# A layernorm's reciprocal root computed on 128 columns instead of 512, in a fused RWKV, attention and MoE kernel

## The edit

The variance matmul is cut in four: each quarter of the 512 columns goes through its own group of 32 columns of the TensorE array, with a weight of 32 columns, and lands on its own 32 partitions of the same 128 columns of the bank. ln_rstd then works on 128 columns: one logarithm, and two exponentials. The second of them has a bias of -1000 on the odd partitions, so it is zero there. A new VectorE step (ln_parts) subtracts the second from the first into a float32r tile: even partitions then hold the low half of the root, odd ones the high half. A new TensorE step (ln_spread), four float32r matmuls with constant weights that select two rows each, adds the halves and spreads them to all partitions and the 512 columns. The selecting weights are copied once at the start (setup_select). The two tiles of loaded tokens become one, so load n waits until chunk n-1's tokens are used instead of chunk n-2's. The map of matmul results to banks (HOME) and the lists of all five engines are new; ScalarE's list changes tables 65 times counting the first load, where it had 67. Cut to its core:

```diff
-        xtok = [sb(f"xtok_{i}", [128, TILES + 1, C]) for i in range(2)]
+        xtok = sb("xtok", [128, TILES + 1, C])
...
         sqr = {s: sb("sqr_" + s, [128, N]) for s in "cahe"}
-        
+        log_v, r_hi = (
+            {s: sqr[s][:, 128 * i:128 * i + 128].bitcast(dt) for s in "cahe"}
+            for i, dt in enumerate((F32, F32R)))
+        r_parts = {s: sb("r_parts_" + s, [128, 128], F32R)[:, :] for s in "cahe"}
+        select = sb("select", [128, TILES, 128], F32R)
+
...
-                after(sp, s_norm, n - 1)
-                after(sp, s_z, n - 1)
-                after(sp, s_xT, n - 1)
+                after(sp, s_norm, n)
+                after(sp, s_z, n)
+                after(sp, s_xT, n)
                 for half in range(2):
                     row = TC * half
                     if n < NCH - 1:
-                        sp.dma_start(xtok[n % 2][row:row + TC, 0:TILES, :], x_rows[half, cols(1, n)]).then_inc(s_x[n % 2], 16)
+                        sp.dma_start(xtok[row:row + TC, 0:TILES, :], x_rows[half, cols(1, n)]).then_inc(s_x, 16)
                     else:
-                        sp.dma_start(xtok[n % 2][row:row + TC - 1, 0:TILES, :], x_rows[half, T - TC + 1:T]).then_inc(s_x[n % 2], 16)
-                        sp.dma_start(xtok[n % 2][row + TC - 1:row + TC, 0:TILES, :], x_rows[half, 0:1]).then_inc(s_x[n % 2], 16)
+                        sp.dma_start(xtok[row:row + TC - 1, 0:TILES, :], x_rows[half, T - TC + 1:T]).then_inc(s_x, 16)
+                        sp.dma_start(xtok[row + TC - 1:row + TC, 0:TILES, :], x_rows[half, 0:1]).then_inc(s_x, 16)
...
-            load_x(1); load_x(2); load_x(3); load_x(4); load_x(5); load_x(6); load_x(7); store(0); store(1)
+            load_x(1); load_x(2); load_x(3); load_x(4); load_x(5); load_x(6); store(0); load_x(7); store(1)
...
-            tm_bm(0); tm_kcarry(0); tm_am(0); tm_dcarry(0); tm_bb(0); tm_dl(0); tm_kcarry(1); tm_bm(1); tm_am(1)
...
+            tm_bm(0); tm_am(0); tm_kcarry(0); tm_dcarry(0); tm_bb(0); tm_dl(0); tm_kcarry(1); tm_bm(1); tm_am(1)
...
+            def setup_select():
+                act.wait_ge(s_load_rest, 16 * LOADS_REST)
+                a.copy(select[:, :, :], boot[:, U_SELECT:U_CM].rearrange("p (i c) -> p i c", c=C)).then_inc(s_sel, 1)
...
             def ln_rstd(j, st):
                 table(EXP_LN)
                 act.wait_ge(s_var[st], j + 1)
-                a.activation(sqr[st][:, :], ps(variance[st], j)[:, :], ACT.Ln, bias=eps).then_inc(s_lnr[st], 1)
+                a.activation(log_v[st], ps(variance[st], j)[:, 0:128], ACT.Ln, bias=eps).then_inc(s_lnr[st], 1)
                 act.wait_ge(s_lnr[st], j + 1)
-                a.activation(ps(variance[st], j)[:, :], sqr[st][:, :], ACT.Exp, scale=-0.5).then_inc(s_rstd[st], 1)
+                a.activation(ps(variance[st], j)[:, 128:256], log_v[st], ACT.Exp, scale=-0.5)
+                a.activation(r_hi[st], log_v[st], ACT.Exp, scale=-0.5,
+                             bias=cst[:, K_HIDE:K_HIDE + 1]).then_inc(s_re[st], 1)
...
+            def ln_parts(j, st):
+                dve.wait_ge(s_re[st], j + 1)
+                v.tensor_tensor(r_parts[st], ps(scales[st], j)[:, 128:256], r_hi[st], ALU.subtract).then_inc(s_parts[st], 1)
...
             def ln_var(j, st):
                 pe.wait_ge(s_sq[st], j + 1)
 
-                t.matmul(ps(variance[st], j)[:, :], mean, sqr[st][:, :], start=True, stop=True).then_inc(s_var[st], 1)
+                for i in range(TILES):
+                    ins = t.matmul(ps(variance[st], j)[32 * i:32 * i + 32, 0:128], mean[:, 0:32],
+                                   sqr[st][:, 128 * i:128 * i + 128], start=True, stop=True)
+                ins.then_inc(s_var[st], 1)
+
+            def ln_spread(j, st):
+
+                if j == 0:
+                    pe.wait_ge(s_sel, 1)
+                pe.wait_ge(s_parts[st], j + 1)
+                for i in range(TILES):
+                    ins = t.matmul(ps(variance[st], j)[:, 128 * i:128 * i + 128], select[:, i, :], r_parts[st],
+                                   start=True, stop=True)
+                ins.then_inc(s_rstd[st], 1)
 
...
-                pe.wait_ge(s_x[n % 2], 32 * (n // 2) + (32 if n < NCH - 1 else 64))
-                transposes(ps("xT", n), xtok[n % 2], s_xT)
+                pe.wait_ge(s_x, 32 * n + (32 if n < NCH - 1 else 64))
+                transposes(ps("xT", n), xtok, s_xT)
...
-            ex_gelu(7, 4); ln_rstd(6, "e"); ex_gelu(7, 5); ex_gelu(7, 6); ex_gelu(7, 7); ex_store(6)
-            ln_keep(7, "e"); ln_square(7, "e"); ln_rstd(7, "e"); ex_store(7)
...
+            ex_gelu(7, 4); ex_gelu(7, 5); ex_gelu(7, 6); ex_gelu(7, 7); ln_square(7, "e"); ln_rstd(7, "e")
+            ex_store(6); ln_keep(7, "e"); ex_store(7)
...
-            ex_out(7, 2); ex_out(7, 3); ex_out(7, 4); ln_var(6, "e"); pe.wait_ge(s_kept["e"], 7); ex_in(7, 5)
-            ex_in(7, 6); ex_in(7, 7); ex_transpose(6); ex_out(7, 5); ex_out(7, 6); ex_out(7, 7); ln_var(7, "e")
...
+            pe.wait_ge(s_kept["e"], 7); ex_in(7, 5); ex_in(7, 6); ex_out(7, 4); ex_out(7, 5); ex_in(7, 7)
+            ex_out(7, 6); ln_spread(6, "e"); ex_out(7, 7); ln_var(7, "e"); ex_transpose(6); ln_spread(7, "e")
```

More of the change, by code:

```diff
@@ L183, in build @@
         s_pad = sem("s_pad")
[L185 removed]
+        s_x = sem("s_x")
         s_stats, s_mv, s_r1, s_q2, s_lnq, s_lnvq, s_r12 = (
@@ L207, in build @@
         s_lnr = {s: sem("s_lnr_" + s) for s in "cahe"}
+        s_re = {s: sem("s_re_" + s) for s in "cahe"}
+        s_parts = {s: sem("s_parts_" + s) for s in "cahe"}
         s_rstd = {s: sem("s_rstd_" + s) for s in "cahe"}
@@ L232, in build @@
         HOME = {
[L233 to L260, removed]
+            "xT": "06335775",
+            "xlT": "11051271",
+            "zT": "22272364",
+            "k": "46240076",
+            "v": "77314322",
+            "r": "51075234",
+            "cc": "45512035",
+            "cv": "53317537",
+            "hid": "56115365376762231713647172575650",
+            "mlp": "63260437",
+            "ac": "60737426",
+            "av": "66450030",
+            "q": "23166072",
+            "kq": "67570233",
+            "vq": "07401506",
+            "sc": "73172070",
+            "sT": "63136262",
+            "aT": "7412644352744676",
+            "ex": "7643264314231231640017014761347657257257270524232346702313207613",
+            "out": "15333420",
+            "hv": "16632452",
+            "lg": "65537316",
+            "mk": "35127175",
+            "pre": "3434374364406471035353521257205553153050707361302032413026413726",
+            "moe": "52011570",
+            "ev": "21504654",
+            "oT": "64521513",
+            "bo": "0",
             "m0": "3",
@@ new lines, in _ @@
+            ln_rstd(7, "a"); at_mask(5); ln_rstd(4, "e"); at_hhi(6); ex_gelu(5, 0); at_qkv(7, 0); at_qkv(7, 1)
+            at_qkv(7, 2); ex_gelu(5, 1); ex_gelu(5, 2); ex_gelu(5, 3); at_st(7); at_mask(6); ex_gelu(5, 4)
+            at_exp(7); ex_gelu(5, 5); at_phi(7); ex_gelu(5, 6); ex_gelu(5, 7); at_attn(7, 0); at_attn(7, 1)
+            ex_gelu(6, 0); ln_square(5, "e"); ex_gelu(6, 1); ln_rstd(5, "e"); ex_store(4); ex_gelu(6, 2)
+            ex_gelu(6, 3); ln_keep(5, "e"); ln_square(7, "h"); ln_rstd(7, "h"); ex_store(5); at_hhi(7)
@@ new lines, in _ @@
+            tm_t12(0); tm_m12(2); tm_aa(0); tm_d(1); tm_stats(3); tm_y(0); tm_v(1); tm_q2(3); tm_t12(1); tm_vq(3)
+            tm_k(2); tm_m12(3); tm_mscan(2); ln_parts(0, "c"); tm_norm(3); cm_scale(0); tm_aa(1); tm_r(2); cm_xlo(0)
+            cm_gate(0); tm_d(2); cm_kk(0, 0); tm_y(1); cm_kk(0, 1); cm_relu2(0, 0); cm_relu2(0, 1); cm_kk(0, 2)
+            tm_v(2); cm_relu2(0, 2); tm_t12(2); tm_stats(4); cm_kk(0, 3); ln_parts(1, "c"); tm_q2(4); cm_relu2(0, 3)
+            cm_scale(1); tm_k(3); cm_o1(0); cm_xres(0); tm_mscan(3); cm_xlo(1); cm_gate(1); tm_vq(4); tm_r(3)
@@ new lines, in _ @@
+            cm_kk(1, 0); cm_kk(1, 1); cm_kk(1, 2); cm_relu2(1, 0); cm_relu2(1, 1); tm_aa(2); cm_relu2(1, 2)
+            cm_kk(1, 3); tm_d(3); cm_relu2(1, 3); tm_m12(4); tm_y(2); cm_o1(1); cm_xres(1); tm_v(3)
+            ln_parts(0, "a"); tm_norm(4); tm_t12(3); at_scale(0); ln_parts(2, "c"); tm_aa(3); tm_stats(5)
+            cm_scale(2); at_prod(0, 0); tm_y(3); cm_xlo(2); cm_gate(2); ln_parts(1, "a"); tm_r(4); tm_k(4)
+            cm_kk(2, 0); tm_mscan(4); cm_kk(2, 1); at_scale(1); cm_relu2(2, 0); cm_relu2(2, 1); cm_kk(2, 2)
@@ new lines, in _ @@
+            at_prod(0, 1); at_prod(0, 2); ln_parts(3, "c"); at_prod(0, 3); at_prod(1, 0); tm_d(4); cm_relu2(2, 2)
+            at_prod(1, 1); at_prod(1, 2); at_prod(1, 3); cm_kk(2, 3); at_smax(0); at_sub(0); cm_scale(3); at_ssum(0)
+            cm_xlo(3); at_soft(0); at_smax(1); at_sub(1); at_plo(0); at_ssum(1); at_soft(1); cm_kk(3, 0); tm_t12(4)
+            cm_relu2(2, 3); tm_v(4); tm_q2(5); tm_norm(5); cm_o1(2); cm_xres(2); cm_relu2(3, 0); tm_vq(5); tm_aa(4)
```

(79 more changed lines are left out.)

426 lines of the change are left out of this document (170 added, 256 removed).

## What the kernel has to compute

```python
x = x + attn_ref(layernorm(x))        # time mix: WKV recurrence over 512 steps; channel mix
    # x1 = x + r * wkv(k, v);  xn = layernorm(x1, g2, b2)                      -> "c"
    # out = x1 + rr * (square(relu(hidden(xn))) @ W_cp)
x = x + ffn_ref(layernorm(x))         #                                        -> "a"
    # h = layernorm(x + attention(x), ln1_g, ln1_b)                            -> "h"
    # out = layernorm(h + expert[top-2 choice](h), ln2_g, ln2_b), 8 experts    -> "e"
def layernorm(x):
    mu = mean(x); var = mean((x - mu) ** 2)
    return (x - mu) * rsqrt(var + 1e-5)
```

## Where the time went without the edit

| | before |
|---|---|
| time, median of 3 | 453.23 us |
| profiled execution: its time, its span | 454.02 us, 452.2 us |
| TensorE matmul busy | 371.7 us (82%), 1326 matmuls |
| TensorE weight load busy | 194.4 us |
| VectorE busy | 339.4 us (75%), 680 instructions |
| ScalarE busy | 357.2 us (79%), 579 instructions |
| of that, table loads | 67 x 1283 ns, 86.0 us |
| GpSimd busy | 160.0 us (35%) |
| mean granted TensorE clock | 0.926 |

### Profiler output for the unedited kernel

One profiled execution on the slowest core, in us unless ns is written; L12 is line 12 of the kernel. 1 busy time (PEld: TensorE's weight loads), 2 busy tenths in 40 slices (PEclk: granted clock), 3 DMA queues, 4 the chain that ended last, 5 costly groups with the idle time before them and its releaser, 6 DMA issues.

```text
span 452.2 us, 4949 instructions
## 1 busy us (share of the span) xinstructions
PE 371.7 (82%) x1326; PEld 194.4 (43%) x1326; DVE 339.4 (75%) x680; ACT 357.2 (79%) x579; POOL 160.0 (35%) x151
## 2 busy tenths in 40 slices
PE   0197177569945959899999999999999999999992
PEld 0164032334312325445545445555455554565540
DVE  4178999999999999846979769689899577562211
ACT  2196999879967688779987797999887977878573
POOL 2014553353135764401434703564127017053100
PEclk9997566899985798899999999999999999999997
DMA  6410000000000000000100001001000100011002
GB/s 209 159 47 24 10 14 23 1 1 23 1 1 0 0 2 0 1 0 1 23 2 1 0 0 25 1 1 23 0 2 0 25 1 0 0 25 24 2 0 46
DMA packets 10352, 8.16 MB, mean 18 GB/s; under 512 B 828, under 2 KB 9812, under 8 KB 10196
## 3 DMA queue, kind: packets, MB, share of 16 engines
q1 hardware_dynamic: 10324, 7.84, 6.4%
HBM read 5.74 MB, written 2.10 MB: 17 GB/s over the span
## 4 chain that ended last, share of the span: by engine, by line
PE 46%; DVE 20%; ACT 16%; issue 9%; POOL 3%; DMA 3%; SPq 2%; DVEq 0%; ACTq 0%; POOLq 0%
PE p L1405 9%; PE p L1390 7%; ACT L462 5%; PE p L1328 3%; PE p L1233 3%; PE p L1336 3%; DMA xtok<-x 3%; PE p L1225 3%; PE p L1317 2%; PE p L1392 2%; PE p L1311 2%; PE p L1358 2%; DVE prod L1102 2%; DVE kk L1033 2%; POOL prod L425 2%
## 5 line engine op out<-in xcount | busy, mean ns | idle before, releaser
L462 ACT ACT_TABLE_LOAD x67 | 86.0, 1283 | 1.9 <-PEq L1598 0.7
L425 POOL TENSOR_TENSOR prod<-prod 128x512 f32<-128x512 f32 (+1 forms) x48 | 71.2, 1500 | 45.2 <-DVE prod L1102 43.8
L1390 PE MATMUL p<-h,w 128*128 128x512 f32 x192 | 68.5, 482 | 0.2 <-ACT attn L688 0.2
L1405 PE MATMUL p<-he,wt 128*128 128x512 f32 x128 | 61.4, 597 | 0.0
L712 ACT ACTIVATE he<-p,be_c 128x512 f32<-128x512 f32 x64 | 42.6, 688 | 11.6 <-PE p L1392 7.6
L1102 DVE TENSOR_TENSOR prod<-p,kv 128x512 f32<-128x512 f32 x64 | 40.1, 683 | 7.4 <-PE p L1358 7.2
L1390 PEld LDWEIGHTS p<-h,w 128*128 128x128 f32 x192 | 35.9, 191 | 18.0 <-issue 12.6
L1311 PE MATMUL p<-xg,wcm 128*128 128x512 f32 x96 | 32.0, 462 | 12.5 <-DVE pr L1094 4.6
L1061 DVE TENSOR_TENSOR prod<-p,kv 128x1024 f32<-128x1024 f32 x32 | 37.3, 1218 | 3.7 <-ACT kv L665 3.6
L429 POOL TENSOR_TENSOR h<-h,h 128x512 fp32r<-128x512 f32 x8 | 10.2, 1273 | 78.4 <-ACT h L693 78.4
L1317 PE MATMUL p<-kk,wt 128*128 128x512 f32 x64 | 32.0, 609 | 5.6 <-DVE kk L1033 5.6
(11 more groups left out here) (207 smaller groups left out, 833.9 us busy)
## 6 DMA issues: line engine op xcount, KB each, us to landing
xtok<-x SPq DMA_DIRECT2D x14, 128.0 KB, 2.9
out<-otok SPq DMA_DIRECT2D x14, 128.0 KB
prod<-setup_only SPq DMA_DIRECT2D x1, 1536.0 KB, 8.1
wt<-weights SPq DMA_DIRECT2D x1, 576.0 KB, 8.2
wt<-weights SPq DMA_DIRECT2D x1, 256.0 KB, 3.5
pen<-penalty_rows SPq DMA_DIRECT2D x1, 256.0 KB, 10.4
xtok<-x SPq DMA_DIRECT2D x2, 126.0 KB
out<-otok SPq DMA_DIRECT2D x2, 126.0 KB
```

The lines of the kernel that those rows point to most:

```text
L425: g.tensor_tensor(a, a, b, ALU.add).then_inc(s_add, 1)
L462: a.preload_act_table_set(functions)
L1390: t.matmul(ps("pre", 8 * j + e)[:, :], w1[:, wp, e * C:e * C + C], h2[j % 2][:, hp, :], start=(wp + hp == 0), stop=False)
L1405: t.matmul(ps("moe", j)[:, :], wt[:, W_2 + e * C:W_2 + e * C + C], he[:, (8 * j + e) % 3, :], start=False, stop=(e == E - 1)).then_inc(s_m ...
```

## A guess before measuring

VectorE was taken as the limit from 100 to 180 us, TensorE from 260 to 350 us; 453.2 - 4 (TensorE) - 3 (ScalarE) + 3 (VectorE) + 1 (loads) gave about 450 us, expected 449.5, range 440 to 460.

## Measured

New time over old: 0.9906, so faster.

| | before | after |
|---|---|---|
| time, median of 11 runs each | 453.10 us | 448.84 us |
| ratio of the times, 95% interval | | 0.9906 (0.9876 to 0.9935) |
| profiled execution: its time, its span | 454.02, 452.2 us | 449.8, 448.0 us |
| TensorE matmul busy | 371.7 us | 373.8 us |
| VectorE busy | 339.4 us | 344.4 us |

A forecast was written before the change was run, and what follows sets the result against it.

The forecast's parts named there:

- -4 (TensorE): Variance matmul in column groups plus spread: about 0.1 to 0.25 us less per layernorm, some 4 us over 22 layernorms.
- 3 (ScalarE): Logarithm and exponentials on 128 columns: about 0.3 us less per layernorm, 10 us in all, 3 us counted in the sum.
- 3 (VectorE): One added operation on 128 columns per layernorm: about 0.3 us, 9 us in all, 3 us where VectorE is the limit.
- 1 (loads): Single token tile puts a load behind the use of the last one: perhaps 1 us in the first chunks.
- the lists taken as neutral: New engine lists: no term in the sum, said to move the time by some us either way.
- the class within 1%: Outcome class of a time within 1% of the kernel before: chance 0.26.
- The way from square to root: Chain of each layernorm from square to root: claimed to keep its length, with two more hand-overs.
- The single tile of tokens: One tile for loaded tokens, each load behind the last one's use: perhaps 1 us, in the first chunks.
- The strongest way to the slower side: Two new hand-overs leave queues waiting in order, ln_parts delaying TensorE: 0.3 us of work and as much waiting, 20 layernorms.
- the forecast's slow case: Hand-overs waiting in order while VectorE is full until 180 us: about 460 us; slower by over 1% had chance 0.30.

## Looking back

### Why the predicted time held although two of its terms did not

The forecast was 449.5 us, and 448.84 us were measured. The direction and the time came out, the sum behind them did not. That the time was met within 1 us is in good part luck: the sum was -4 (TensorE) - 3 (ScalarE) + 3 (VectorE) + 1 (loads), with the lists taken as neutral. In the runs TensorE's saving does not show, the new lists alone cost about 3 us, and the narrow root, all its parts together, gives 7 to 8 us back in them. The gain of 0.94% also fell into the class within 1%, which had been given the smallest chance, 0.26.

**The main cause.** The gain of 4.3 us is not that of one part. The new lists start the experts 4.5 us earlier (first expert matmul at 182.4 us instead of 186.9), and the narrow root, that is the root computed on 128 columns and everything that belongs to it, keeps the remainder at its old length (265.6 us against 265.3). The earlier start is the lists' alone: with the layernorm of before in them the experts started at 184.3 us in one run and at 180.4 us in another. Each part without the other loses: with the new lists and the layernorm of before the kernel took 457.22 us, ratio 1.0078 (1.0042 to 1.0114), with 274.0 us behind the first expert matmul in the profiled execution. That run still waited for the root in the places of the split and the spread; without these waits it took 456.22 us, ratio 1.0067, with 272.1 us behind the first expert matmul. With the new layernorm in the lists of before it took 481.12 us; there the places of the added steps were read from one trace, so a better order of the old kind could lose less. In the new lists the narrow root is worth 1.6 to 1.7%, 7.3 to 7.8 us, the difference between the ratios 1.0067 or 1.0078 and 0.9906.

**Why the root is worth that.** It works through ScalarE. The operations of the new layernorm last 0.26 us less there, 8.3 us in all, and because short operations overlap with their neighbours the engine's busy time, table loads and a new copy set aside, fell by 11.4 us. An additional exponential on 128 columns per layernorm, which raised ScalarE's busy time by 6.2 to 6.4 us, cost 3.1 us when it stood behind the root (ratio 0.9975) and 5.9 us ahead of it (1.0037). With the old layernorm, half of the exponential's columns left out, 6.8 us of ScalarE's time, gave back 4.1 us (1.0078 to 0.9988). So between 60% and nearly all of ScalarE's time on the way to a root reaches the end, each time with some 2 us of uncertainty. As an estimate from these shares, the 11.4 us are worth 7 to 11 us, enough for the 7.3 to 7.8 us found. These are a balance: VectorE's split and the spread must cost something, and the variance matmul, 0.43 us ahead of the logarithm instead of 1.08, may give something. Those parts were not measured one by one, and their shares stay open.

**TensorE, forecast as 4 us saved on the path: failed twice.** The variance was sized rightly (0.3 to 0.5 us forecast, 0.43 us measured). The spread was taken from a row of transposes at up to 0.6 us, and took 0.76 us; together 1.19 us against 1.08 us, so nothing was saved, and TensorE's total went from 371.7 to at least 373.8 us. The forecast's own figures had not given the saving either: 1.08 - 0.3 - 0.6 = 0.18 us at best and 1.08 - 0.5 - 0.6 = -0.02 us at worst, where 0.1 to 0.25 us were written, and 4 us over 22 layernorms is the best case. And its weight was wrong: from its busy share of 88.9 of 90 us it was called the limit, but with half of the spreading matmuls left out, 8.7 us of TensorE's busy time (6.8 us by the spread's own rows), the kernel took 447.67 us (0.9884, 0.9859 to 0.9909), not distinguishable from the kernel after. A busy share is no proof of a limit here: every engine runs a fixed list, and TensorE's idle time rose from 74.2 to 79.9 us in the profiled executions, so most of what it saved it waited instead.

**ScalarE, forecast as 3 us on the path, with the words that little of it lies there: the saving on the engine was right, its share on the path too small.** 10 us saved were forecast from the operations; the operations last 8.3 us less, since the second exponential, with its bias from a tile, took 0.39 us and not 0.30 to 0.35, and the engine's busy time for them fell by 11.4 us. But ScalarE was called second everywhere, and of the two engines tested it is the one whose work counts. It was at 80.1 of 90 us in the late stretch, which was read as slack.

**VectorE, forecast as 9 us added and 3 us of it on the path.** The split took 0.28 us, 9.1 us in all, as forecast. Its share on the path was not measured by itself, so the 3 us are neither confirmed nor refuted. In the stretch where VectorE is full, 100 to 180 us, it was busy 77.2 us after and 78.2 us before: the new lists moved other work of VectorE out of it, as chunks 4 and 5 do their time mix later.

**The way from square to root, forecast to keep its length.** It grew from 7.3 to 9.4 us on average, and from logarithm to product at the very end from 1.42 to 2.19 us. On average it is the lists, which place other work between: the old layernorm in the new lists has 9.2 to 9.6 us. At the very end it is the layernorm itself, by 0.77 us, for the split and the spread.

**The single tile of tokens, forecast as 1 us.** With two tiles the kernel took 447.22 us, ratio 0.9858 (0.982 to 0.9896): 1.6 us less in the median, 2.2 us by the ratios, within the uncertainty.

**The lists, forecast as some microseconds either way.** This step was the weakest: they were treated as noise around the sum. The strongest way to the slower side, hand-overs waiting in order, is what the new layernorm does in lists that were not made for it: 28 us over the kernel before, where the forecast's slow case lay 7 us over it. That it did not happen in the kernel after is the work of the new lists, and the forecast had no row that could say so.

### What to carry to other kernels

In a kernel of fixed queues, an operation and its place in the queues are one change: price the added hand-overs with the order that goes with them, and find out by a cut at a milestone (here the first expert matmul) whether the order or the operation moved the time. To learn which engine a microsecond is worth saving on, add a small operation to it, once on the way to what others wait for and once behind, and read what it added from the engine's busy total, not from its length times its count (6.4 us against 9.4 us here); a busy share of over 90% does not tell. When many short matmuls replace one long one, count the first one at its full latency and each further one at its spacing, and compare the sum with the old matmul before calling it a saving.

### What the runs showed of the hardware that was not expected

Operations on ScalarE that follow each other without a wait overlap: an exponential on 128 columns of 0.29 us started 0.10 us before the one ahead of it ended and held the engine for 0.20 us. So four short operations hold it for less than the sum of their lengths.

The exponential on 128 columns into the matmul banks took 282 ns as the first after the logarithm and 263 ns behind another exponential; into an on-chip tile as float32 it took 310 and 293 ns in the same two places. The one into such a tile as float32r with a bias from a tile took 386 ns in the later place. Between 293 and 386 ns lie 93 ns, and the runs here have no case with only the output's type or only the bias changed. The type is the less likely cause: from the banks into an on-chip tile, 128x512 took 578 ns as a float32 copy and 577 ns as a float32r cast. "ScalarE: Activation LUTs" of the Trainium skill says, in the section on what ACT_TABLE_LOAD costs, that each operand that points to one value per partition adds about 93 ns to an activation; the 93 ns measured agree. If so, a quarter of the second exponential's time is the price of its bias.

A table load on ScalarE lasts 1283 ns, and in the kernel before 1.31 us passed from the end of the operation ahead of it to the start of the next one, in all of its changes of table but one. Beyond the load itself the rows show only this 0.03 us, and that no operation overlaps with a load.

Four matmuls of 128 columns with four different weights take about 0.76 us as a group and two take about 0.55 us, some 0.1 us for each further one, so the group's start costs more than the further matmuls.

The granted clock is no guide to the time of a run: of two executions of the kernel after, one at a mean clock of 0.931 took 447.81 us and one at 0.944 took 451.84 us.
